# Expert tiles of 256 rows in place of 128 in a fused embedding, attention and mixture-of-experts kernel

### What is the reference?

```python
t = h2.reshape(-1, d)                      # 2592 x 192
logits = t @ gate_w.T + gate_b
top_val, top_idx = jax.lax.top_k(logits, 2)
score = jax.nn.softmax(top_val, axis=-1)
cw = jnp.zeros((T, E)).at[jnp.arange(T)[:, None], top_idx].add(score)
for e in range(8):
    he = gelu(t @ w1[e].T + b1[e])         # 192 -> 768
    ye = he @ w2[e].T + b2[e]              # 768 -> 192
    out = out + cw[:, e:e + 1] * ye
return x + out
```

### Which lines change?

A tile is 256 rows, so 28 tiles cover every split. Each tile has two halves (`SUBS`) of 128 rows. An `up` product streams 256 columns for each weight load, and the hidden values come in three parts (four PSUM banks in rotation) in place of two. `down` makes 36 products, 18 for each half. The rows of a tile lie two by two on the partitions, the padding blocks have 256 rows, and the result of a tile goes out in two scatters.

```diff
+SUBS = 2
+WIDE = SUBS * TILE
-TILES = (TOP * TOKENS + EXPERTS * (TILE - 1)) // TILE
+TILES = (TOP * TOKENS + EXPERTS * (WIDE - 1)) // WIDE
...
+        def hidden_bank(u, third):
+            return ps_s[:, (u * THIRDS + third) % BANKS, 0:PER_THIRD * WIDE]
+        def by_two(rows):
+            return rows.rearrange("(p s) d -> p s d", s=SUBS)
...
-                sp.dma_start(t["routed"][bass.ds(counts[e] + e * REGION, TILE), :], padding[:, :]).then_inc(padded, 16)
+                sp.dma_start(by_two(t["routed"][bass.ds(counts[e] + e * REGION, WIDE), :]), padding[:, :, :])\
+                    .then_inc(padded, 16)
...
-                sp.dma_start(picked[:, u, :], t["routed"][bass.ds(row[0], TILE), :]).then_inc(picked_in[u], 16)
+                sp.dma_start(picked[:, u], by_two(t["routed"][bass.ds(row[0], WIDE), :])).then_inc(picked_in[u], 16)
...
+                for s in range(SUBS):
+                    nc.gpsimd.indirect_dma_start(
+                        out=t["out"],
+                        out_offset=bass.IndirectOffsetOnAxis(ap=picked[:, u, s, DIM + 1:DIM + 2].bitcast(U32), axis=0),
+                        in_=ys[:, u, s, :], in_offset=None, compute_op=ALU.add)\
+                        .then_inc(ys_out[u], 16)
...
                 for c in range(CHUNKS):
-                    last = pe.transpose((ps_a, ps_v)[p][0:KC, c * TILE:(c + 1) * TILE],
-                                        picked[:, u, c * KC:(c + 1) * KC], ident[:, :])
+                    for s in range(SUBS):
+                        at = (c * SUBS + s) * TILE
+                        last = pe.transpose((ps_a, ps_v)[p][0:KC, at:at + TILE],
+                                            picked[:, u, s, c * KC:(c + 1) * KC], ident[:, :])
...
-                            last = pe.matmul(ps_s[:, 2 * p + half, m * TILE:(m + 1) * TILE],
+                            last = pe.matmul(bank[:, m * WIDE:(m + 1) * WIDE],
                                              w1[0:k, bass.ds(first + at, 128)], xs[0:k, p, x, c, :],
                                              start=(i == 0), stop=(i == len(steps) - 1))
...
+                for s in range(SUBS):
+                    for third in range(THIRDS):
+                        if s == 0:
+                            pe.wait_ge(h_ready, j * THIRDS + (third + 1))
+                        for m in range(PER_THIRD):
+                            for i, (h, w) in enumerate(((1, 0), (0, 0), (0, 1))):
+                                at = (w * HIDDEN_CHUNKS + third * PER_THIRD + m) * DIM
+                                last = pe.matmul((ps_q, ps_o)[p][:, s * DIM:(s + 1) * DIM],
+                                                 hs[:, p, h, third, m, s * TILE:(s + 1) * TILE],
+                                                 w2[:, bass.ds(first + at, DIM)], ...)
```

More of the change, by code:

```diff
@@ L46 @@
 TILE = 128
-REGION = TOKENS + TILE
-TILES = (TOP * TOKENS + EXPERTS * (TILE - 1)) // TILE
+SUBS = 2
+WIDE = SUBS * TILE
+REGION = TOKENS + WIDE
+TILES = (TOP * TOKENS + EXPERTS * (WIDE - 1)) // WIDE
 ROW = DIM + 2
@@ L69 @@
 W_SCALE = 256.0
-HALVES = 2
-PER_HALF = HIDDEN_CHUNKS // HALVES
+THIRDS = 3
+PER_THIRD = HIDDEN_CHUNKS // THIRDS
+BANKS = 4
 COMBINE = 8
@@ L106, in build @@
         seen = sb("seen", [SEQ, 2, EXPERTS])
-        padding = sb("padding", [TILE, ROW])
+        padding = sb("padding", [TILE, SUBS, ROW])
         cnt = sb("cnt", [1, EXPERTS])
@@ L223, in build @@
         b2 = sb("b2", [TILE, EXPERTS, DIM])
[L224 to L230, removed]
+        picked = sb("picked", [TILE, SLOTS, SUBS, ROW])
+        x32 = sb("x32", [KC, 2, CHUNKS, WIDE])
+        xs = sb("xs", [KC + 1, 2, 2, CHUNKS, WIDE], F16)
+        h32 = sb("h32", [TILE, 2, THIRDS, PER_THIRD, WIDE])
+        hs = sb("hs", [TILE, 2, 2, THIRDS, PER_THIRD, WIDE], F16)
+        y = sb("y", [TILE, 2, SUBS, DIM])
+        ys = sb("ys", [TILE, SLOTS, SUBS, DIM])
         ps_s = ctx.enter_context(nc.psum_tensor("ps_s", [128, ROWS, 512], F32))
@@ L463, in _ @@
             sp.wait_ge(route_in, 16 * ROUTE_LOADS)
-            sp.dma_start(t["out"][TOKENS:TOKENS + TILE, :], padding[:, 0:DIM]).then_inc(out_done, 16)
+            sp.dma_start(by_two(t["out"][TOKENS:TOKENS + WIDE, :]),
+                         padding[:, :, 0:DIM]).then_inc(out_done, 16)
             for c in range(IMAGES // COMBINE):
@@ L474, in _ @@
             for e in range(EXPERTS):
-                sp.dma_start(t["routed"][bass.ds(counts[e] + e * REGION, TILE), :], padding[:, :]).then_inc(padded, 16)
-            sp.dma_start(t["routed"][EXPERTS * REGION:EXPERTS * REGION + TILE, :], padding[:, :]).then_inc(padded, 16)
+                sp.dma_start(by_two(t["routed"][bass.ds(counts[e] + e * REGION, WIDE), :]), padding[:, :, :])\
+                    .then_inc(padded, 16)
+            sp.dma_start(by_two(t["routed"][EXPERTS * REGION:EXPERTS * REGION + WIDE, :]), padding[:, :, :])\
+                .then_inc(padded, 16)
             sp.wait_ge(padded, 16 * (EXPERTS + 1))
@@ L484, in fetch @@
                 if known is None or known >= SLOTS:
-                    sp.wait_ge(ys_out[u], quad * 16)
-                sp.dma_start(picked[:, u, :], t["routed"][bass.ds(row[0], TILE), :]).then_inc(picked_in[u], 16)
+                    sp.wait_ge(ys_out[u], quad * (16 * SUBS))
+                sp.dma_start(picked[:, u], by_two(t["routed"][bass.ds(row[0], WIDE), :])).then_inc(picked_in[u], 16)
             tiles(sp, fetch, row_i, (EXPERTS * REGION,))
@@ L651, in send @@
                 if known is None or known >= 1:
-                    pool.wait_ge(ys_out[(u - 1) % SLOTS], (quad if u == 0 else quad + 1) * 16)
+                    pool.wait_ge(ys_out[(u - 1) % SLOTS], (quad if u == 0 else quad + 1) * (16 * SUBS))
                 tt(tick[:, :], minus_one[0:1, :], eps[0:1, :], ALU.mult).then_inc(ticked, 1)
[L655 to L659, removed]
+                for s in range(SUBS):
[4 more added lines that the diff above has]
+                        .then_inc(ys_out[u], 16)
             pool.wait_ge(out_done, 16 * (IMAGES // COMBINE + 1))
@@ L663, in _ @@
             for u in range(SLOTS):
-                pool.wait_ge(ys_out[u], 16 * TILES // SLOTS)
+                pool.wait_ge(ys_out[u], 16 * SUBS * (TILES // SLOTS))
         @block.scalar
@@ L788, in _, with activate @@
             act.dma_start(b2[:, :, :], t["eb"].to_broadcast([TILE, EXPERTS, DIM])).then_inc(b2_in, 16)
-            def activate(j, p, known):
-                for half in range(HALVES):
+            def activate(j, u, known):
+                p = u % 2
+                for third in range(THIRDS):
                     if known is None or known >= 2:
[L794 to L797, removed]
+                        act.wait_ge(h_ready, j * THIRDS + (third + 1 - 2 * THIRDS))
+                    act.wait_ge(h_ps, j * THIRDS + (third + 1))
+                    nc.scalar.activation(h32[:, p, third], hidden_bank(u, third)
+                                         .rearrange("h (c n) -> h c n", c=PER_THIRD),
                                          ACT.Gelu, scale=1 / W_SCALE).then_inc(h32_ready, 1)
@@ L800, in activate @@
                         act.wait_ge(y_ps, j - 1)
-                    act.wait_ge(h32_ready, j * HALVES + (half + 1))
-                    nc.scalar.copy(hs[:, p, 0, half], h32[:, p, half]).then_inc(h_hi_ready, 1)
+                    act.wait_ge(h32_ready, j * THIRDS + (third + 1))
+                    nc.scalar.copy(hs[:, p, 0, third], h32[:, p, third]).then_inc(h_hi_ready, 1)
             def weigh(j, u, quad, known):
                 if known is None or known >= SLOTS:
-                    act.wait_ge(ys_out[u], quad * 16)
+                    act.wait_ge(ys_out[u], quad * (16 * SUBS))
                 act.wait_ge(picked_in[u], quad * 16 + 16)
                 act.wait_ge(y_added, j + 1)
-                nc.scalar.activation(ys[:, u, :], y[:, u % 2], ACT.Copy, scale=picked[:, u, DIM:DIM + 1])\
-                    .then_inc(ys_ready, 1)
+                for s in range(SUBS):
+                    last = nc.scalar.activation(ys[:, u, s], y[:, u % 2, s], ACT.Copy,
+                                                scale=picked[:, u, s, DIM:DIM + 1])
+                last.then_inc(ys_ready, 1)
             def step(j, u, quad, known, _):
                 if known is None or known + 1 < TILES:
-                    activate(j + 1, (u + 1) % 2, None if known is None else known + 1)
+                    activate(j + 1, (u + 1) % SLOTS, None if known is None else known + 1)
                 weigh(j, u, quad, known)
@@ L1122, in _ @@
             nc.vector.tensor_copy(cnt_i[:, :], cnt[:, :]).then_inc(tables, 1)
-            then(nc.vector.tensor_scalar(need[:, :], cnt[:, :], float(TILE - 1), None, ALU.add))
+            then(nc.vector.tensor_scalar(need[:, :], cnt[:, :], float(WIDE - 1), None, ALU.add))
             then(nc.vector.tensor_copy(need_i[:, :], need[:, :]))
```

(61 more changed lines are left out.)

### Where does the old version spend its time?

How to read it: one execution, slowest core, us unless ns; L and a number is a source line. 1 busy time by engine, 2 the same in 40 slices (tenths; PEclk the granted TensorE clock), 3 DMA queues, 4 the chain that set the end, 5 groups by cost and what they waited for, 6 DMA issues and landing times.

```text
span 1153.5 us, 31509 instructions
## 1 busy us (share of the span) xinstructions
PE 914.3 (79%) x10696; PEld 790.4 (69%) x10697; DVE 726.1 (63%) x2400; ACT 471.1 (41%) x932; POOL 490.0 (42%) x832
## 2 busy tenths in 40 slices
PE   0688497877889985788898888898629998899985
PEld 0687386766778884677787777787527776777764
DVE  5457566676676674577877888787744444444442
ACT  0113243443443332455555545555414444344442
POOL 4933334334334436335565646565622333322322
PEclk9888555555555565565555565555558999899998
DMA  8645202112100000000000000010032222222221
GB/s 193 164 132 144 73 2 78 46 41 82 45 0 0 0 1 1 2 2 12 28 13 9 30 9 13 9 30 10 24 97 30 30 36 34 34 31 34 34 34 22
DMA packets 30955, 46.41 MB, mean 40 GB/s; under 512 B 5688, under 2 KB 24027, under 8 KB 30883
## 3 DMA queue, kind: packets, MB, share of 16 engines
q1 hardware_dynamic: 19096, 33.16, 10.4%
q0 software_dynamic: 9984, 8.76, 5.2%
q10 hardware_dynamic: 1834, 3.95, 1.3%
HBM read 32.92 MB, written 11.72 MB: 39 GB/s over the span
## 4 chain that ended last, share of the span: by engine, by line
PE 35%; issue 24%; POOL 18%; DVE 13%; DMA 6%; ACT 2%; SPq 1%; POOLq 1%; DVEq 0%; ACTq 0%
PE ps_s L1398 13%; POOL p_lo L582 9%; PE ps_q L1283 6%; PE ps_q L1212 4%; DMA pixT<-in_pixT 3%; POOL routed L641 2%; DVE mpad L1051 2%; PE ps_o L1291 2%; PE ps_q L1411 2%; PE ps_v L1298 2%; DVE x L1161 2%; DVE xs L1170 1%; POOL rstd_s L616 1%; PE ps_a L1327 1%; POOL stream L625 1%
## 5 line engine op out<-in xcount | busy, mean ns | idle before, releaser
L582 POOL TENSOR_TENSOR p_lo<-probs,p_hi 81x243 f16<-81x243 f32 x256 | 164.7, 674 | 184.6 <-ACT probs L741 183.5
L1283 PE MATMUL ps_q<-aT,w_qk 96*128 96x81 f16 x2304 | 169.4, 271 | 41.1 <-DVE aT L994 26.4
L1283 PEld LDWEIGHTS ps_q<-aT,w_qk 96*128 96x128 f16 x2304 | 158.2, 145 | 53.8 <-DVE aT L994 30.3
L1398 PE MATMUL ps_s<-xs,w 97*128 97x128 f16 (+1 forms) x1728 | 160.2, 237 | 28.8 <-issue 17.9
L1398 PEld LDWEIGHTS ps_s<-xs,w 97*128 (+1 forms) x1728 | 127.9, 103 | 62.6 <-issue 39.1
L1174 DVE TENSOR_TENSOR hs<-h,hs 128x384 f16<-128x384 f32 x96 | 53.0, 553 | 126.6 <-ACT hs L802 126.6
L1342 PE MATMUL ps_q<-values,p_hi 81*81 81x33 f16 x768 | 106.8, 220 | 9.4 <-DVE k_low L1037 5.2
L1342 PEld LDWEIGHTS ps_q<-values,p_hi 81*81 81x81 f16 x768 | 101.9, 168 | 14.2 <-issue 6.9
L1344 PE MATMUL ps_q<-values,p_lo 81*81 81x17 f16 x768 | 104.8, 209 | 0.0
L1344 PEld LDWEIGHTS ps_q<-values,p_lo 81*81 81x81 f16 x768 | 99.5, 170 | 0.0
L654 POOL TENSOR_TENSOR tick<-minus_one,eps 1x1 f32<-1x1 f32 x48 | 8.6, 180 | 203.2 <-ACT ys L810 174.9
(11 more groups left out here) (223 smaller groups left out, 2016.6 us busy)
## 6 DMA issues: line engine op xcount, KB each, us to landing
w_whole<-in_e SPq DMA_DIRECT2D x16, 576.0 KB
pix<-in_pix SPq DMA_DIRECT2D x16, 367.5 KB
pixT<-in_pixT SPq DMA_DIRECT2D x16, 367.5 KB, 4.7
picked<-routed SPq DMA_DIRECT2D x48, 97.0 KB, 1.9
w_center<-in_w_center SPq DMA_DIRECT2D x5, 576.0 KB, 11.5
out<-stream SPq DMA_DIRECT2D x4, 486.0 KB
w_qk<-in_qk ACTq DMA_DIRECT2D x2, 576.0 KB
routed<-rows,slot POOLq DMA_INDIRECT x64, 2.6
```

What stands on the lines that cost most here:

```text
L582: last = tt(p_lo[:, p, r], probs[:, r], p_hi[:, p, r], ALU.subtract)
L1283: last = pe.matmul(ps_q[:, (a * GROUPS + g) * SEQ:(a * GROUPS + g + 1) * SEQ], w_qk16[:, block, w, c, a, g, :], aT[:, p, x, c, :], start=( ...
L1398: last = pe.matmul(ps_s[:, 2 * p + half, m * TILE:(m + 1) * TILE], w1[0:k, bass.ds(first + at, 128)], xs[0:k, p, x, c, :], start=(i == 0), ...
```

### How fast was the old version?

| | |
|---|---|
| median time | 1153.44 us (1153.13 to 1155.74) |
| the profiled execution's own time | 1155.36 us |
| its span in the trace | 1153.5 us |
| TensorE (PE) matmul busy | 914.3 us, 79% |
| VectorE (DVE) busy | 726.1 us, 63% |
| ScalarE (ACT) busy | 471.1 us, 41% |
| GpSimd (POOL) busy | 490.0 us, 42% |
| `up` products, L1398 | 1728, 160.2 us busy |
| first `up` product of the expert stage | at 857.34 us |

### What happened to the run time?

Run time went down by 5.1%.

The changed kernel takes 1095.46 us (median of 4, 1091.4 to 1097.18) against 1153.85 us: a ratio of 0.9486, 95% interval 0.9458 to 0.9515. Its profiled execution has a span of 1093.5 us, 60.0 less than before. The first upward product starts at 860.66 us, 3.3 later than before, so the expert stage up to the end has shrunk from 296.2 to 232.8 us.

What follows compares the result with a forecast made beforehand. TensorE was taken to bound the round: start to 886.5, 26 rounds of 8.1 (210.6), six quad boundaries 22, last downward group 3.4 and tail about 15 gave 1138 us, 8 times in 10 between 1123 and 1152.

Steps and rivals of the forecast that it cites:

- TensorE itself now bounds the round: Expert-stage round: products and transposes sum to 8.1 us, longer than products plus VectorE's chain of about 2.5 us.
- Six quad boundaries at 1.7 us idle and 2 us of low clock: Between passes of the expert loop: TensorE idles 1.7 us, then loses 2 us to low clock; 22 us in all.
- A downward product of 93 ns, so 3.4 us for 36: Downward products in each round: they keep 192 columns and 93 ns; twice as many take 3.4 us.
- The start: Before the steady rounds: doubled padding blocks put first products near 863, two half-clock upward groups and more reach 886.5 us.
- The tail: After the last downward group: about 15 us, 3 more than before, since two scatters of 1.55 us follow one another.
- The rival: Upward products: unhidden weight loads add 56 ns to the 90; group 5.3 us, end about 1170 us; no separate chance given.
- An upward product of 128 columns takes 90 ns: Upward products of the old kernel: 90 ns each, against 112 ns at half the granted clock.
- TensorE waits out each chain: Old kernel's round: TensorE waits for VectorE's chain for the next tile; upward groups begin 5.39 us apart.

### Why the time fell by 58 us, where the forecast gave 15

The main cause is TensorE's own queue. Every weight address in the expert stage is computed there at run time: 1728 in the kernel before, 1008 after, by count in the traces. In every kernel that computes them the trace shows one starting 124 ns after another (the median), whether two of them serve three products or six and whatever the products stream. Before, that queue paced the products: 24 computations at 124 ns are 2.98 us of an upward group that took 3.24. With fixed addresses (every tile then takes the first expert's weights, and the table load at a quad boundary goes too) the 36 products of 128 columns fell from 3.24 to 2.21 us, and the kernel of before from 1154.6 to 1111.5 us. After the change each address serves twice the rows: the same 2.98 us stand against 3.96 us of products, and the computations are hidden. With fixed addresses the round stays at 7.37 us. The test the other way: with 256-row tiles and 128-column products the kernel takes 1100.5 us while both halves of a tile share their addresses, and 1154.3 us when the second half computes its own, 48 for an upward group. The group grows by 1.89 us, 28 of them by 53 us, and the kernels differ by 53.7. That the slower one lands at the time of before, with 1680 computations against 1728, is in part chance: it also runs 1024 more padding rows and has fewer quad boundaries.

The streams of 256 columns, which the change seems to be about, are not the cause. With 72 products of 128 columns per tile and the addresses shared, the upward group takes 4.07 us against 3.96, 3 us in the whole kernel. Nor is the wait for VectorE: with VectorE's chain cut to 8 columns, the kernel of before took 1144.6 us against 1154.6, 10 us less.

The forecast was 1138 us (1123 to 1152), faster. Its direction was right, its size too small: the span ended 44 us earlier than the sum.

| term | forecast, us | in the trace, us |
|---|---|---|
| up to the end of the first downward group | 886.5 | 880.07 |
| 26 rounds | 26 x 8.1 = 210.6 | 26 x 7.37 = 191.6 |
| six quad boundaries beyond those rounds | 22 | 2.7 |
| last downward group | 3.4 | 3.1 |
| tail | 15 | 16.0 |
| end | 1138 | 1093.5 |

A round is one tile's 36 upward products, with the transposes and downward products of its neighbours; a quad is one pass of the loop, four tiles.

- "TensorE itself now bounds the round" was right: between 880 and 1075 us TensorE never waits for VectorE's chain.
- "Six quad boundaries at 1.7 us idle and 2 us of low clock" was the step that failed. It carried the idle time of the old kernel over as a fixed price of a boundary. At most 0.46 us of it are left, the granted clock is 1.00 in every quad, and the term is 19 us smaller. The traces show why. At a boundary TensorE's queue runs a branch (0.21 us) and loads ten entries of the weight table into registers (1.08 us before, 1.15 to 1.24 after), and from the start of the branch to the first upward product it takes 1.8 to 1.9 us before and 1.9 to 2.0 after. That work did not shrink. Before, the branch starts 0.07 us after the last downward product has started, so almost all of it is idle time; after, it starts 1.3 us ahead of that product, and the downward products cover it. The wait for VectorE has no part in it: with VectorE's chain cut to 8 columns the kernel of before still stands for 1.65 us. The low clock, priced at 2 us, was 0.7 us of an old quad (23.7 us, and 23.0 in the one at full clock).
- "A downward product of 93 ns, so 3.4 us for 36" was mis-sized. The 1.65 us of 18 products (92 ns each) run from the first start to the last end, and a single product lasts about 246 ns in the trace, three times the distance to the next one. From start to start 36 take 2.97 us, 82.5 ns each. With 3.96 us for the upward products in place of 4.1, and 0.44 for the transposes in place of 0.65, the round is 7.37 us in place of 8.1, 19 us in all.
- The start was priced too high by 6.4 us: doubled padding blocks were to make the first products 5.7 us later, but held their queue for only 1.0 us more, and the products came 3.3 us later. The second upward group was priced at half the clock; the clock rose within it, and it took 5.78 us where the first took 7.44.
- The tail was right to 1 us.
- The rival, that weight loads aren't hidden and add to longer streams (146 ns a product, 1170 us), is refuted: a product of 256 columns takes 110 ns.
- "An upward product of 128 columns takes 90 ns", taken as what the array needs, was wrong although it changed no term of the sum. The timeline of the kernel before held the warning: at half the clock the product took 112 ns (4.02 us for 36), so an array that sets the pace would take 56 at the full clock. The 90 didn't follow the clock, so they weren't the array's.
- "TensorE waits out each chain", the forecast's account of the old round, gave VectorE a part that belonged to the queue: TensorE waited for that chain 7.0 us in all between 870 and 1141 us.

The Trainium skill, "TensorE: Matmul & The Clock Gate", section "Back-to-back issue gap", gives columns / 2.4 + 2.5 ns at the full clock as the isolated gap from one product to the next, without a budget for weight loads: 56, 82.5 and 109 ns for 128, 192 and 256 columns. The traces agree: 56.5 (72 products in 4.07 us), 82.5 and 110. The same section puts a sustained stream of weight loads and products at about 81 ns for 128 columns; here the measurement decides, and with addresses shared or fixed such pairs run at 56.5 ns.

What stays open: why one address computation follows another only after 124 ns when it is busy for 46. In the fixed-address kernels the table load goes with the computations. How the 43 us of fixed addresses with 128 rows divide between load and computations isn't settled; the fetch behind the scatter bounded that kernel as well.

### What carries over to other kernels?

Where TensorE takes operands at addresses known only at run time, list its instructions and compare the same group of products at two granted clocks: a duration that doesn't follow the clock isn't the array's. Then let each computed address serve more work, by more columns or more products, before spending effort on the products themselves. An idle time at a loop's boundary is not a constant: the work behind it stays (1.9 us from branch to first product here), but a queue that is ahead of the array does it under running products, so don't carry the idle time over into a kernel whose products are longer.

### What was not expected of the hardware?

- Halving the weight loads at equal columns was worth 0.11 us in 4.07 us: here the load hides almost wholly behind a 128-column product.
- A table load into TensorE's registers took 1.07 to 1.24 us for 10 entries and 1.57 to 1.59 us for 15.
- With fixed addresses and 128 rows, TensorE waited 0.3 to 1.2 us in most rounds for rows whose fetch stood behind a scatter: the next limit of the small tile. With 256 rows in the same four slots TensorE waited 0.2 us for a fetch, once between 880 and 1075 us, though two scatters of 1.55 us follow one another.
